# Second projection of a small ViT block by chunks, and a reordered tail: fillers, a divided tree path, other stores

## The chip, the cores and the metric

The kernel runs on one core of a Trainium2 chip (trn2). The metric is device time in microseconds (us), smaller is better. The profile is that of one execution. TensorE is called PE (PEld for its weight loads), VectorE DVE, ScalarE ACT, GpSimd POOL and SyncE SP; SP, ACT and POOL issue the DMAs.

## What is computed

64 images of 64 x 64 x 3 are cut into 16 patches each and projected to 192 features; a class token is put in front of every image, attention with 12 heads runs over the 17 tokens of an image, and a feed-forward layer follows that is a walk down a binary tree of 21 nodes, two residual layers in all. All is in float32.

```python
h = einsum('bnd,de->bne', patches(x), W) + b + pos_emb          # 768 -> 192
h = concatenate([cls_tok, h], axis=1)                           # 17 tokens
h = h + attention(layernorm(h), w_qkv, b_qkv, w_out, b_out)     # softmax(q k * scale + 1) v
n = layernorm(h)
logits = einsum('bsd,nd->bsn', n, weights_in)                   # 21 nodes
# ten steps: new_idx = clip(2 * idx + 1 + (logit[idx] > 0), 0, 20)
h = h + einsum('bsn,nd->bsd', gelu(logit at each visited node), weights_out)
```

## The kernel before

**Tiles and stages.** The 1024 patch tokens are eight tiles of 128 (0 to 7), and the 64 class tokens are a ninth (8, `TILES`). The front of the kernel works in four stages `s` of 16 images, two tiles `t` each. Each engine has one list of instructions in a fixed order, written out by hand at the end of its block (PE's is lines 952 to 1019); semaphores join them. There is no scheduler: what stands behind a waiting instruction on its engine waits too.

**Projections.** The patches of a stage are six chunks of 128 features (`KC`). `project_first` (L739 to L745) goes chunk by chunk with both tiles inside, since the loads come in four pieces; its two sums lie in two banks of PSUM. `project_patches(s)` (L747 to L758) does one tile after the other, and both sums share a bank. Stage 1's patches come in two halves of three chunks: SP loads one (L243, semaphore `in_x[1]`), ACT the other (L418, `in_x1b`). Tile 0 waits for the second half before its fourth chunk (L755, L756). A matmul in float32 is two records in the profile. Behind stage 1's projection PE turns the biases (L767 to L770, copied by ACT, `bias_copied`), takes the means of the tree's input weights (`mean_win`, L772), turns the output weights (`turn_wout`, L779, copied by ACT, `woT_copied`), turns the normalised tokens of stage 0 and goes on to the projection of stage 2.

**Middle.** Keys, queries, values, scores, softmax and output of the four stages follow, software-pipelined over PE, DVE and ACT; values go through DRAM and back (L216 to L239).

**Tail.** `TREES` (L184) puts the nine tiles into three groups: tiles 0 to 3, tiles 4 and 5, and tiles 6, 7 and 8. For each group DVE scales the logits (`scale_logits`, L627, after POOL's root `root2`), ACT takes the gelu (`gelus`), POOL (groups 0 and 1) or DVE (group 2) works out which nodes are on the path (`tree_path`, L186 to L204, small dependent steps), DVE multiplies both to coefficients (`coefficients`, L633), PE transposes them (`turn_coef`, L933), ACT copies the result (`copy_cT`, L409), and PE multiplies with the node weights (`tree_out`, L940 to L950): one matmul for each tile, of 32 rows, each tile of a group in another strip of 32 rows of the array. `finish` (L640) adds two tiles of the result to the residual, `finish_cls` (L643) the class tile's; each raises `fin_ready`. The class tile's matmul has 64 columns of weights instead of 128, and its result goes to bank 2, once the first addition has emptied it (L947).

The order in the tail is: PE `project_last(0)`, `project_last(1)`, `project_cls`, `turn_coef(0)`, `tree_out(0)`, `turn_coef(1)`, `turn_coef(2)`, `tree_out(1)`, `tree_out(2)`. DVE: last residuals and statistics, `scale_logits(1)`, `tree_path` of group 2, `scale_logits(2)`, `coefficients(1)`, `coefficients(2)`, then the additions of tiles 0 and 2, 1 and 3, 4 and 5, 6 and 7, and of the class tile (L716 to L731).

**Stores.** `store_patches(eng, done, t, h, s, n)` (L206) stores the half `h` of a tile's 64 partitions, for the even (`t` = 0) or odd tile of `n` stages. Each of the first two additions is followed by one store on SP and one on POOL, the third by four on ACT, the fourth by two on SP and two on POOL, and the class token's by one on SP (L263 to L273, L331 to L336, L470 to L473). SP's block ends when all have landed.

`idle_matmuls` (L735) are matmuls of zeros on 128 columns; before, eight of them stand at the start of PE's list.

## Time and profile before

| what | value |
|---|---|
| device time, median of 3 runs | 84.17 us (83.58 to 84.87) |
| the profiled execution's own device time | 84.23 us |
| its span, first to last instruction | 82.2 us |
| granted TensorE clock, mean share | 0.969 |
| busy: PE / PEld / DVE / ACT / POOL | 72.7 / 62.0 / 49.3 / 35.2 / 15.3 us |
| chain that ended last | PE 63%, DMA 13%, DVE 8%, SP's queue 5% |
| DMA | 7.42 MB in 17087 packets |

Device time covers the span and what lies around it, here 2.03 us. Busy times are the union of an engine's instructions; matmuls are pipelined, so the duration of one holds its way through the array. The chain is followed back from the last instruction to whatever released each step. The times of the rows below are us from the start of the span.

### The profile page before, as it was taken

To read this page: it belongs to the slowest core of one execution; us is meant where nothing else is said; L and a number is where in the kernel's file an instruction comes from. 1 tells how busy PE (TensorE), PEld (TensorE's weight loads), DVE (VectorE), ACT (ScalarE), POOL (GpSimd) and SP (SyncE) were. 2 spreads that over 40 slices of the span, in tenths; PEclk is the share of its full clock that TensorE was granted. 3 is DMA by queue.
4 is the path that set the end of the run, shared out by engine and by line. 5 is a ranking of instruction groups with operands and counts; after the bars stand their busy time and mean duration, and the time that the engine had idled before them with its cause. 6 is when DMAs were issued, how large, how long until landed. Compare 5 with 4: busy or idle time off the path is not lost.

```text
span 82.2 us, 2453 instructions
## 1 busy us (share of the span) xinstructions
PE 72.7 (88%) x999; PEld 62.0 (75%) x999; DVE 49.3 (60%) x146; ACT 35.2 (43%) x80; POOL 15.3 (19%) x48
## 2 busy tenths in 40 slices
PE   4998979999999999999999999999989999942800
PEld 4997958799698999888887899879887688521300
DVE  4600397910679425497859358785375886998720
ACT  0069950440001931915960973268846554033100
POOL 2000007130003303000000000000032731761750
PEclk9999999999999999999999999999999999999755
DMA  1899999910002352020353102043544000000284
GB/s 24 292 414 273 313 334 300 351 50 0 0 12 96 37 50 19 6 98 6 29 57 82 39 0 79 24 46 30 48 42 46 0 0 8 0 0 0 47 247 113
DMA packets 17087, 7.42 MB, mean 90 GB/s; under 512 B 13811, under 2 KB 16181, under 8 KB 17077
## 3 DMA queue, kind: packets, MB, share of 16 engines
q1 hardware_dynamic: 15780, 4.62, 25.9%
q10 hardware_dynamic: 1136, 2.36, 8.9%
q0 software_dynamic: 160, 0.30, 1.4%
q8 instruction: 8, 0.13, 0.7%
q14 instruction: 3, 0.02, 0.1%
HBM read 5.62 MB, written 1.65 MB: 88 GB/s over the span
## 4 chain that ended last, share of the span: by engine, by line
PE 63%; DMA 13%; DVE 8%; SPq 5%; ACTq 2%; issue 1%; ACT 1%; POOL 1%; POOLq 1%; DVEq 0%
PE ps L757 14%; PE ps L827 13%; DMA x_sb<-x_in 10%; PE ps L821 8%; PE ps L890 6%; PE ps L861 6%; SPq L228 5%; PE ps L910 4%; DMA vd<-v_scratch 3%; PE ps L874 3%; PE ps L810 2%; DVE stats L486 2%; PE ps L949 2%; PE ps L905 1%; PE ps L801 1%
## 5 line engine op out<-in xcount | busy, mean ns | idle before, releaser
L757 PE MATMUL ps<-first,x_sb 128*128 128x192 f32 x72 | 12.6, 329 | 0.6 <-DMA x_sb<-x_in 0.6
L757 PEld LDWEIGHTS ps<-first,x_sb 128*128 128x128 f32 x72 | 11.7, 196 | 0.9 <-DMA x_sb<-x_in 0.9
L827 PE MATMUL ps<-hnT,wqk 96*128 96x256 f32 (+3 forms) x48 | 11.5, 382 | 0.0
L827 PEld LDWEIGHTS ps<-hnT,wqk 96*128 96x128 f32 (+1 forms) x48 | 8.8, 189 | 1.4 <-issue 0.3
L372 ACT ACTIVATE kdb<-ps,small 64x256 f32<-64x256 f32 x16 | 6.2, 464 | 7.8 <-PE ps L827 7.8
L278 POOL TENSOR_TENSOR rstd<-ve,mhalf 128x2 f32<-128x2 f32 (+1 forms) x5 | 3.4, 684 | 26.1 <-DVE ve L495 26.1
L287 POOL TENSOR_TENSOR rstd<-ve,mhalf 128x2 f32<-128x2 f32 (+1 forms) x4 | 3.0, 744 | 28.2 <-DVE ve L495 28.2
L890 PE MATMUL ps<-vd,pT 102*32 102x102 f32 x256 | 7.3, 254 | 0.5 <-DMA vd<-v_scratch 0.3
L890 PEld LDWEIGHTS ps<-vd,pT 102*32 102x32 f32 x256 | 5.5, 109 | 2.0 <-issue 1.7
L910 PE MATMUL ps<-wox,oT 96*128 96x213 f32 (+1 forms) x32 | 6.8, 350 | 0.0
L399 ACT ACTIVATE oT<-ps 96x256 f32<-96x256 f32 x8 | 5.1, 637 | 3.9 <-PE ps L905 3.9
L394 ACT ACTIVATE pT<-ps 102x512 f32<-102x512 f32 x8 | 4.8, 598 | 4.5 <-PE ps L874 3.5
L821 PE MATMUL ps<-wvx,hnT 96*128 96x213 f32 (+1 forms) x32 | 6.6, 349 | 0.0
L523 DVE TENSOR_TENSOR hx<-ps,posbias 128x384 f32<-128x384 f32 x4 | 2.2, 558 | 7.2 <-PE ps L757 7.2
L362 ACT ACTIVATE hnT<-ps 96x512 f32<-96x512 f32 x4 | 2.4, 591 | 9.3 <-PE ps L810 9.2
L821 PEld LDWEIGHTS ps<-wvx,hnT 96*128 96x128 f32 (+1 forms) x32 | 5.7, 189 | 0.6 <-issue 0.5
L910 PEld LDWEIGHTS ps<-wox,oT 96*128 96x128 f32 (+1 forms) x32 | 5.5, 190 | 0.5 <-ACT oTc L400 0.3
L587 DVE TENSOR_REDUCE smax<-ps 128x48 f32<-128x816 f32 x4 | 4.0, 1006 | 2.9 <-PE ps L861 2.9
L346 ACT ACTIVATE vd<-idle 102x3072 f32<-102x3072 f32 x2 | 5.4, 2760 | 0.0
L579 DVE TENSOR_TENSOR kda<-ps,mask 128x512 f32<-128x512 f32 x8 | 5.1, 682 | 0.4 <-PE ps L827 0.4
L387 ACT ACTIVATE ex<-dif 128x408 f32<-128x408 f32 x8 | 4.3, 540 | 1.8 <-PE ps L874 1.8
L874 PE MATMUL ps<-small,ex 128*102 128x128 f32 x32 | 5.0, 279 | 0.0
(115 smaller groups left out, 124.1 us busy)
## 6 DMA issues: line engine op xcount, KB each, us to landing
x_sb<-x_in ACTq DMA_DIRECT2D x1, 768.0 KB, 10.1
x_sb<-x_in SPq DMA_DIRECT2D x1, 768.0 KB, 11.9
v_scratch<-v_sb SPq DMA_DIRECT2D x4, 192.0 KB, 2.1
vd<-v_scratch SPq DMA_DIRECT2D x24, 32.0 KB, 2.8
first<-first_in ACTq DMA_DIRECT2D x1, 448.0 KB, 6.1
first<-first_in SPq DMA_DIRECT2D x1, 448.0 KB, 5.6
x_sb<-x_in SPq DMA_DIRECT2D x1, 384.0 KB, 7.6
x_sb<-x_in ACTq DMA_DIRECT2D x1, 384.0 KB, 8.3
```

The lines of the kernel that those rows point to most:

```text
L346: sc.activation(vd[:, i, :, 0:C], idle[0:KR, 0:C].unsqueeze(1).to_broadcast([KR, 2 * SB, C]), ACT.Copy).then_inc(vd_zero, 1)
L372: sc.activation(patch_places(kdb[:, s, n]), by_image(qbB[64:P, 0:TOK]), ACT.Copy, scale=mask[0:64, n:n + 1])
L394: sc.activation(pT[:, i], pTB[i][0:KR].rearrange("p (g q) -> p g q", g=4), ACT.Copy).then_inc(pT_copied, 1)
L399: sc.activation(oT[0:C, :, s, i].rearrange("p c n b -> p c b n"), src[:, :, :, 1:NT], ACT.Copy)
L579: last = dve.tensor_tensor(kda[:, s].rearrange("p h (t b n) -> p h t b n", t=2, n=NT)[:, :, t, :, 1:], by_image(kaB[:, 0:TOK])[:, t].unsqu ...
L757: last = pe.matmul(embedB[s][:, t], patches[s][:, k, t:TOK:2], wtok[:, k], start=(k == 0), stop=(k == KC - 1))
L821: last = pe.matmul(valB[:, t], hnT[0:C + c, c, tokens(s) + t * P:tokens(s) + (t + 1) * P], wvx[0:C + c, c], start=(c == 0), stop=(c == 1))
L827: last = pe.matmul(dst[:, 0:n], wqk[0:C + c, c, col * P:(col + 1) * P], hnT[0:C + c, c, tokens(s):tokens(s) + n], start=(c == 0), stop=(c ...
L861: last = pe.matmul(scB[32 * j:32 * j + 32, q, g * QH * NT:(g + 1) * QH * NT], queries_at[base:base + 64, s, a:a + 32], keys_at[base:base + ...
L874: last = pe.transpose(pTB[i][0:KR, g * P:(g + 1) * P], ex[:, i, g], ident[:])
L890: last = pe.matmul(attB[i][32 * j:32 * j + 32, 2 * g + c], pT[:, i, 2 * g + c, 32 * j:32 * j + 32], vd[:, s % 2, 4 * (4 * g + j) + 2 * c + i],
L910: last = pe.matmul(dst, oT[0:C + c, c, s, t].rearrange("p n b -> p (n b)"), wox[0:C + c, c], start=(c == 0), stop=(c == 1))
```

## The change

- Stage 1's projection gets a function of its own, `project_second`: chunk by chunk, both tiles inside, the sums in banks 6 and 7 (`embedB[1]`). It waits for the first half of the patches, does three chunks of both tiles, waits for the second half and does the rest.
- Banks move with it: turned class tokens to bank 2, means to bank 0, turned output weights to bank 5, where the biases are too. `turn_wout` comes before `mean_win`. Stage 2's projection (bank 5) now waits for `woT_copied` beside `bias_copied`.
- The transpose of group 0's coefficients goes to bank 7 and stands between `project_last(0)` and `project_last(1)`; the wait for the last residual moves from it to `tree_out(0)`. The results of tiles 0 to 3 lie in banks 2 to 5 in order.
- Idle matmuls (fillers) into bank 1: three ahead of `tree_out(0)`, six ahead of `turn_coef(1)`, two ahead of `turn_coef(2)`.
- `tree_path` takes a function `between`, called after its second step down. DVE does in it, in the midst of group 2's path: the wait for tree 0, the addition of tiles 0 and 1, the scaling of group 2 and the coefficients of group 1. Group 2's coefficients now wait for the end of the path by a semaphore.
- `tree_out(2)` does the class tile first, with a semaphore of its own, then tiles 6 and 7. DVE's order is tiles 0 and 1, 2 and 3, 4 and 5, class tile, 6 and 7.
- A store now takes a half of the partitions of both tiles of one stage. SP: both halves of stages 0 and 1, one half of stages 2 and 3. POOL: the other half of stage 2 and the class tokens. ACT: the other half of stage 3. There are 9 stores instead of 13.

```diff
--- before.py
+++ after.py
@@ -116,9 +116,9 @@
         warm_gelu = sb("warm_gelu", [P, 1])
 
         ps = ctx.enter_context(nc.psum_tensor("ps", [P, 8, 512], fp32))
-        embedB = [ps[:, 3:5, 0:D]] + [ps[:, b, 0:2 * D].rearrange("p (t d) -> p t d", t=2) for b in (0, 5, 3)]
+        embedB = [ps[:, 3:5, 0:D], ps[:, 6:8, 0:D]] + [ps[:, b, 0:2 * D].rearrange("p (t d) -> p t d", t=2) for b in (5, 3)]
         idleB = ps[:, 2, 0:P]
-        clsTB, biasB, meanB, woTB, trB = ps[:, 7], ps[:, 5], ps[:, 6], ps[:, 2], ps[:, 1]
+        clsTB, biasB, meanB, woTB, trB = ps[:, 2], ps[:, 5], ps[:, 0], ps[:, 5], ps[:, 1]
         vclsB, w2B = ps[:, 1], ps[:, 5]
         valB = ps[:, 0, 0:2 * E].rearrange("p (t e) -> p t e", t=2)
         kaB, qaB, qbB = ps[:, 7], ps[:, 5], ps[:, 6]
@@ -129,9 +129,10 @@
         outB = ps[:, 4, 0:2 * E].rearrange("p (t e) -> p t e", t=2)
         lastB = [ps[:, 5, 0:E], ps[:, 2, 0:E]]
         clsoB = ps[:, 5, 0:E]
-        coefB = [ps[:, b, 0:P] for b in (5, 7, 6)]
-
-        treeB = [(2, 4, 3, 5), (0, 1), (6, 7, 2)]
+        coefB = [ps[:, b, 0:P] for b in (7, 7, 6)]
+        tailB = ps[:, 1, 0:P]
+
+        treeB = [(2, 3, 4, 5), (0, 1), (6, 7, 2)]
 
         in_x = [None] + [sem(f"in_x{s}") for s in range(1, ST)]
         in_x1b = sem("in_x1b")
@@ -183,7 +184,7 @@
 
         TREES = ((0, 4), (4, 2), (6, 3))
 
-        def tree_path(eng, after, g):
+        def tree_path(eng, after, g, between=None):
             t0, nt = TREES[g]
             T = slice(t0, t0 + nt)
             src = h2x[:, T, D:D + NI]
@@ -197,15 +198,17 @@
                                          side[:, T, a:a + n], ALU.mult)
             after(down(side[:, T, 0], 1, 2))
             after(down(path[:, T, 3:7], 3, 4))
+            if between is not None:
+                between()
             eng.tensor_tensor(ends[:, T], path[:, T, 7], path[:, T, 8], ALU.add)
             after(down(path[:, T, 7:NI], 7, NI - 7))
             eng.tensor_copy(path[:, T, NODES:TF - 1], path[:, T, NI:NODES - 1])
             after(eng.tensor_scalar(ends[:, T], ends[:, T], -1.0, 6.0, ALU.mult, ALU.add))
             return eng.tensor_tensor(path[:, T, TF - 1], ends[:, T], path[:, T, NODES - 2], ALU.subtract)
 
-        def store_patches(eng, done, t, h, s, n):
-            dst = out_patch[t::2, 2 * s + h:2 * (s + n):2]
-            eng.dma_start(dst, fin[64 * h:64 * h + 64, 2 * s + t:2 * (s + n):2]).then_inc(done, 16)
+        def store_patches(eng, done, s, h):
+            dst = out_patch[:, 2 * s + h].rearrange("(p t) d -> p t d", t=2)
+            eng.dma_start(dst, fin[64 * h:64 * h + 64, 2 * s:2 * s + 2]).then_inc(done, 16)
 
         @block.sync
         def _(sp):
@@ -260,16 +263,13 @@
             store_values(3)
             load_values(2)
             load_values(3)
-            for t in range(2):
-                sp.wait_ge(fin_ready, t + 1)
-                store_patches(sp, out_done, t, 0, 0, 2)
-            sp.wait_ge(fin_ready, 4)
-            for t in range(2):
-                store_patches(sp, out_done, t, 0, 3, 1)
-            sp.wait_ge(fin_ready, 5)
-            sp.dma_start(out_cls, fin[0:B, TILES]).then_inc(out_done, 16)
-            sp.wait_ge(out_done, 9 * 16)
-            sp.wait_ge(pool_out_done, 4 * 16)
+            for s in range(ST):
+                sp.wait_ge(fin_ready, s + 1 if s < 3 else 5)
+                store_patches(sp, out_done, s, 0)
+                if s < 2:
+                    store_patches(sp, out_done, s, 1)
+            sp.wait_ge(out_done, 7 * 16)
+            sp.wait_ge(pool_out_done, 2 * 16)
 
         @block.gpsimd
         def _(pool):
@@ -328,12 +328,10 @@
             path_of(1)
             root2(2)
             root2(3)
-            for t in range(2):
-                pool.wait_ge(fin_ready, t + 1)
-                store_patches(pool, pool_out_done, t, 1, 0, 2)
+            pool.wait_ge(fin_ready, 3)
+            store_patches(pool, pool_out_done, 2, 1)
             pool.wait_ge(fin_ready, 4)
-            for t in range(2):
-                store_patches(pool, pool_out_done, t, 1, 3, 1)
+            pool.dma_start(out_cls, fin[0:B, TILES]).then_inc(pool_out_done, 16)
 
         @block.scalar
         def _(sc):
@@ -467,10 +465,8 @@
             gelus(2)
             copy_cT(1)
             copy_cT(2)
-            sc.wait_ge(fin_ready, 3)
-            for t in range(2):
-                for h in range(2):
-                    store_patches(sc, out_done, t, h, 2, 1)
+            sc.wait_ge(fin_ready, 5)
+            store_patches(sc, out_done, 3, 1)
 
         @block.vector
         def _(dve):
@@ -717,24 +713,27 @@
             after(sums_last(2))
             spreads((6, 7, TILES), mv2, ve2, ve2_ready)
             scale_logits(1)
-            tree_path(dve, after, 2)
-            scale_logits(2)
-            coefficients(1)
+
+            def other_groups():
+                dve.wait_ge(pe_fin, 1)
+                finish(2, slice(0, 2))
+                scale_logits(2)
+                coefficients(1)
+            after(tree_path(dve, after, 2, other_groups))
             coefficients(2)
-            dve.wait_ge(pe_fin, 1)
-            finish(2, slice(0, 4, 2))
-            finish(4, slice(1, 4, 2))
+            finish(4, slice(2, 4))
             dve.wait_ge(pe_fin, 2)
             finish(0, slice(4, 6))
             dve.wait_ge(pe_fin, 3)
+            finish_cls()
+            dve.wait_ge(pe_fin, 4)
             finish(6, slice(6, 8))
-            finish_cls()
 
         @block.tensor
         def _(pe):
-            def idle_matmuls(n):
+            def idle_matmuls(n, bank=idleB):
                 for _ in range(n):
-                    pe.matmul(idleB, idle[:], idle[:], start=True, stop=True)
+                    pe.matmul(bank, idle[:], idle[:], start=True, stop=True)
 
             def project_first():
                 for i, (a, b) in enumerate(FIRST):
@@ -744,16 +743,23 @@
                             last = pe.matmul(embedB[0][:, t], patches[0][:, k, t:TOK:2], wtok[:, k], start=(k == 0), stop=(k == KC - 1))
                 last.then_inc(pe_h, 1)
 
+            def project_second():
+                for i, loaded in enumerate((in_x[1], in_x1b)):
+                    pe.wait_ge(loaded, 16)
+                    for k in range(3 * i, 3 * i + 3):
+                        for t in range(2):
+                            last = pe.matmul(embedB[1][:, t], patches[1][:, k, t:TOK:2], wtok[:, k], start=(k == 0), stop=(k == KC - 1))
+                last.then_inc(pe_h, 1)
+
             def project_patches(s):
                 pe.wait_ge(in_x[s], 16)
                 if s == 2:
                     pe.wait_ge(bias_copied, 1)
-                elif s == 3:
+                    pe.wait_ge(woT_copied, 1)
+                else:
                     pe.wait_ge(h_added, 1)
                 for t in range(2):
                     for k in range(KC):
-                        if (s, t, k) == (1, 0, 3):
-                            pe.wait_ge(in_x1b, 16)
                         last = pe.matmul(embedB[s][:, t], patches[s][:, k, t:TOK:2], wtok[:, k], start=(k == 0), stop=(k == KC - 1))
                 last.then_inc(pe_h, 1)
 
@@ -777,6 +783,7 @@
                 last.then_inc(pe_mean, 1)
 
             def turn_wout():
+                pe.wait_ge(in_wox, 32)
                 for f in range(2):
                     for c in range(2):
                         a = f * (D + 1) + c * C
@@ -933,8 +940,8 @@
             def turn_coef(g):
                 t0, nt = TREES[g]
                 pe.wait_ge(coef_ready, g + 1)
-                if g == 0:
-                    pe.wait_ge(h2_added, ST + 2)
+                if g == 1:
+                    pe.wait_ge(cT_copied, 1)
                 pe.transpose(coefB[g][0:TF * nt], coef[:, t0:t0 + nt].rearrange("p t f -> p (t f)"), ident[:]).then_inc(pe_cT, 1)
 
             def tree_out(g):
@@ -942,20 +949,23 @@
                 pe.wait_ge(cT_copied, g + 1)
                 if g == 0:
                     pe.wait_ge(in_wnode, 64)
-                for i in range(nt):
+                    pe.wait_ge(h2_added, ST + 2)
+                elif g == 2:
+                    pe.wait_ge(fin_ready, 1)
+                for i in (range(nt) if g < 2 else (2, 0, 1)):
                     r = rows(t0 + i)
-                    if (g, i) == (2, 2):
-                        pe.wait_ge(fin_ready, 1)
                     last = pe.matmul(ps[0:r, treeB[g][i], 0:D], cT[TF * i:TF * (i + 1), g, 0:r], wn[TF * i:TF * (i + 1)], start=True, stop=True)
+                    if i == 2 and g == 2:
+                        last.then_inc(pe_fin, 1)
                 last.then_inc(pe_fin, 1)
 
             pe.wait_ge(idle_set, 1)
             idle_matmuls(WARM)
             project_first()
-            project_patches(1)
+            project_second()
             turn_biases()
+            turn_wout()
             mean_win()
-            turn_wout()
             turn_hn(0)
             turn_cls()
             project_patches(2)
@@ -1009,11 +1019,14 @@
             project_out(2)
             turn_outputs(3, 1)
             project_last(0)
+            turn_coef(0)
             project_last(1)
             project_cls()
-            turn_coef(0)
+            idle_matmuls(3, tailB)
             tree_out(0)
+            idle_matmuls(6, tailB)
             turn_coef(1)
+            idle_matmuls(2, tailB)
             turn_coef(2)
             tree_out(1)
             tree_out(2)
```

## Rows read from the trace of the kernel before

**Rows 1.** The page's 40 slices: busy tenths of PE, granted clock in tenths.
```profile
PE   4998979999999999999999999999989999942800
...
PEclk9999999999999999999999999999999999999755
```

**Rows 2.** Stretch 16.7:59.8: length, busy PE, PEld, DVE, ACT, POOL, clock, DMA share.
```profile
16.70:59.80 43.10, 42.91 (x717) 37.79 (x716) 26.20 (x60) 20.39 (x54) 2.89 (x7) 1.00 0.23 37
```

**Rows 3.** Timeline of PE, three stretches: start us, duration us, instructions, idle before.
```profile
1.05 3.78 PE L737 MATMUL ps<-idle 128*128 128x128 f32 x16 [1.05 <-DVE idle L646]
...
9.49 1.14 PE L757 MATMUL ps<-first,x_sb 128*128 128x192 f32 x6
11.20 3.20 PE L757 MATMUL ps<-first,x_sb 128*128 128x192 f32 x18 [0.57 <-DMA x_sb<-x_in]
...
59.87 0.91 PE L890 MATMUL ps<-vd,pT 102*32 102x102 f32 x32 [0.26 <-DMA vd<-v_scratch]
```

**Rows 4.** The chain that ended last: start us, us, what.
```profile
2.87 8.29 DMA x_sb<-x_in
...
77.74 0.56 DVE fin L641
```

**Rows 5.** Timeline of all engines in the tail.
```profile
71.95 0.37 DVE L616 TENSOR_TENSOR h2x<-ps,hx 64x213 f32<-64x213 f32 x1
...
72.47 0.30 PE L938 MATMUL ps<-small,coef 128*128 128x128 f32 x1 [0.56 <-DVE h2x L616]
...
73.14 0.61 PE L949 MATMUL ps<-wn,cT 32*128 32x192 f32 x8 [0.37 <-ACT cT L412]
...
73.34 0.86 POOL L287 TENSOR_TENSOR rstd<-ve,mhalf 128x3 f32<-128x3 f32 x1 [0.68 <-DVE ve L495]
...
74.08 0.16 DVE L200 TENSOR_TENSOR ends<-path 128x3 f32<-128x3 f32 x1
...
74.65 0.17 DVE L204 TENSOR_TENSOR path<-ends,path 128x3 f32<-128x3 f32 x1
74.73 0.22 DVE L630 TENSOR_TENSOR lgs<-h2x,rstd 128x63 f32<-128x63 f32 x1
74.86 0.22 DVE L638 TENSOR_TENSOR coef<-gel,path 128x64 f32<-128x64 f32 x1
...
75.39 0.26 DVE L638 TENSOR_TENSOR coef<-gel,path 128x96 f32<-128x96 f32 x1 [0.30 <-ACT gel L407]
...
75.56 1.58 DVE L641 TENSOR_TENSOR fin<-ps,h2x 128x384 f32<-128x384 f32 x3
...
78.22 0.34 DVE L644 TENSOR_TENSOR fin<-ps,h2x 64x192 f32<-64x192 f32 x1
```

**Rows 6.** Timeline of SP's DMA issues in the tail.
```profile
76.14 0.67 SPq L208 DMA_DIRECT2D out_patch<-fin  x1
...
76.85 0.62 SPq L208 DMA_DIRECT2D out_patch<-fin  x1
...
79.50 0.59 SPq L270 DMA_DIRECT2D out_cls<-fin  x1
```

**Rows 7.** Stores, us from issue to landing: line L208, then by size.
```profile
DMA to landing us min/median/max: 2.2/2.4/3.0
...
out_patch<-fin SPq DMA_DIRECT2D x2, 96.0 KB, 2.5
...
out_cls<-fin SPq DMA_DIRECT2D x1, 48.0 KB, 2.3
```

**Rows 8.** The page's costliest groups: form xcount, busy us, mean ns, idle.
```profile
L757 PE MATMUL ps<-first,x_sb 128*128 128x192 f32 x72 | 12.6, 329 | 0.6 <-DMA x_sb<-x_in 0.6
```

**Rows 9.** Timeline of PE's weight loads (PEld) in trees 1 and 2.
```profile
76.37 0.30 PEld L949 LDWEIGHTS ps<-wn,cT 32*128 32x128 f32 x4
76.90 0.20 PEld L949 LDWEIGHTS ps<-wn,cT 32*64 32x64 f32 x2 [0.23 <-issue]
```

**Rows 10.** Stretch 77.0 to 77.2 us, columns as in rows 2.
```profile
77.00:77.20 0.20, 0.20 (x2) 0.09 (x2) 0.14 (x1) 0.00 (x0) 0.20 (x1) 0.58 0.00 0
```

## The prediction

> **What bounds the kernel now.** I read the page by slices first. TensorE (PE) is busy in nine tenths or more of nearly every slice up to about 72 us and thins out behind that; its granted clock stands at the full level until the last three slices [rows 1]. Then the stretches: between 16.7 and 59.8 us PE is busy 42.91 of 43.10 us [rows 2]. So up to 71.9 us the kernel is bound by PE, and a gap on PE that closes early moves everything behind it. Then the timeline of PE at the second projection, lines L757: six records (three matmuls of two records each) from 9.49 us, then nothing until 11.20, when the second half of that stage's patches has landed, then 18 records [rows 3]. Last the chain of waits and the timeline of the tail. From 71.95 us the end is a chain of small operations, mostly on VectorE (DVE): last residual, statistics, the tree of group 2, the coefficients, then transpose, tree matmuls, the last addition and its stores [rows 4, 5]. The program ends when the last store has landed: that of the class tokens, issued at 79.50 and landed 2.3 us later [rows 6, 7]. So there are three places to look at: the gap at 10.5 us, the chain from 71.95 to the last addition at 77.74, and the queue of DMA issues between that addition and 79.50.
>
> All times below are on the clock of the profiled execution of before (span 82.2, device time 84.23, so 2.03 lie around the span). The median of the three runs is 84.17, almost the same, so I take no correction for it.
>
> **Part 1, the second projection.** The records follow each other every (1.14 - 0.33) / 5 = 0.16 us, 0.33 being the length of a single record, drain included [rows 3, 8]. The three matmuls of the first tile with the first three chunks are issued by 9.49 + 6 x 0.163 = 10.47; PE then stands until 11.20. That is 0.73 us (the row's own 0.57 counts from the modelled end of the last record). After the change six matmuls, both tiles with three chunks, need only the first half: 9.49 + 12 x 0.163 = 11.45, which is later than 11.20, so the wait is gone, and 12 records more end at 13.40 instead of 14.13. Gain 0.73, if the transfer lands as it did: its chain piece is 8.29 us long from the issue at 2.87 [rows 4], and it may be 0.25 later before it is seen. Nothing is added: as many matmuls of the same form. They now alternate between two banks, as those of the first projection (L744) already do. I bound that from both sides by 0 to 0.1. What is next late on PE: the transposes of biases and of the output weights, whose inputs are there (PE waited for neither), and the third projection, which now also waits for the copy of the output weights on ScalarE (ACT). Turning the weights before the mean, not after, brings that copy some 0.4 forward beside the 0.73, and it has 0.5 in hand. Cost 0, at worst one such copy, 0.5. DVE comes to the addition for stage 1 as soon as it is through with the normalised class tokens, 0.4 earlier instead of 0.73; its result is not needed by PE for another six us. Since PE is then full to 59.8 [rows 2], and the value loads that it meets there start from PE's and DVE's own results, I let the whole 0.73 reach the tail. Bounds: 0 and 0.73; I take 0.73, which is what a PE with 0.2 us of idle time in 43 should give.
>
> **Part 2, the first group of coefficients and the fillers on PE.** The transpose of group 0 moves into PE's queue between the two last output tiles. It is one record of 0.11 to 0.31, in a place where PE waits for ACT anyway: cost 0 to 0.1. It and its copy on ACT no longer stand behind 72.47, after the last residual. Tree 0 waits for the last residual, 71.95 + 0.38 = 72.33 [rows 5]. Ahead of it stand three fillers. A filler is two records of 128 columns; records of that width follow each other every 0.11 at the full clock (half of the 0.22 that the 16 warm-up records in 3.78 us take [rows 3] at the low one), so 0.22 a filler. Three behind the class projection, issued until 71.75, end at 72.4: that costs tree 0 at most 0.1, and tree 0 ends at about 73.05 instead of 73.75. Six more end at 74.35, and PE's next work, the transpose of group 1, can't begin before 74.95: 0.6 in hand. Two more behind it end at 75.5, and group 2's coefficients come at 75.84: 0.3 in hand. So the fillers cost nothing at the full clock. What they can give: the clock fell to its low level at about 77.0 us, in the midst of the last two records (0.58 in the 0.2 us from there) [rows 10]. If it stays up, these take 0.33 and a spacing of 0.26 instead of 0.48 and more: the last record ends about 0.25 earlier. Bounds 0 to 0.3; I take 0.25.
>
> **Part 3, the tree of group 2 is divided.** DVE holds, behind the second step, so where L200 now starts, 74.08 [rows 5]: the wait for tree 0 (over by 73.1, so nothing), the addition for tiles 0 and 1, some 0.47 to the next issue (three in 1.58 with 0.55 each are 0.51 apart, a small wait in it), the scaling of group 2, 0.13, and the coefficients of group 1, 0.13. The scaling needs the root of POOL, there at 74.20. So: addition 74.08, scaling 74.55, coefficients 74.68 to 74.90 instead of 74.86 to 75.08, and the rest of the tree starts at 74.81 instead of 74.08. It then takes, as before, from L200 to L204's end 0.74: until 75.55, and the coefficients of group 2, which must now wait for it, 75.59 to 75.84 instead of 75.39 to 75.65. One addition (0.5) has been moved into the chain in front of them, two small instructions out of the space behind, and ACT's activations no longer have to be waited for (0.30 of idle time goes): net 0.20 later. The transpose starts at 75.89, tree 1 at 76.13, until 76.73 (76.54 before).
>
> **Part 4, the class tile first in tree 2.** Before, two matmuls of 32 x 128 ran side by side (weights from 76.37), and the class tile's, 32 x 64, only from 76.90, when the pair was through: PEld sat 0.23 with the label issue, though its semaphore had been given long before [rows 9]. The four of tree 0, all 32 x 128, did run side by side: eight records in 0.61 [rows 5]. So a change between the two forms costs a drain, some 0.09 beyond the 0.16 of the record before. The new order has this twice: tree 1 (32 x 128), class tile, pair. Class tile from 76.65, its end and pe_fin at 77.23; pair from 77.17, end 77.76. Bounds for the last end: 77.3 (all side by side) and 77.76; I take 77.76, as the row shows the drain.
> The Trainium skill, "TensorEngine Tiling (Array Packing)", section Tiling Modes, Key Properties, says that changing the tiling mode, not just the tile, drains TensorE. By that rule the class tile between two pairs is the worst place for it; the row agrees, and without the rule the sum below would end 0.1 to 0.4 earlier.
> DVE then: tiles 2 and 3 at 75.76 to 76.31, tiles 4 and 5 at 76.77 to 77.32, class token 77.27 to 77.61, tiles 6 and 7 at 77.80 to 78.36. The last of the big additions was at 77.74 to 78.30, the class token's 78.22 to 78.56 [rows 4, 5]. So for all of parts 2 to 4 together DVE ends only 0.20 earlier (78.36 for 78.56).
>
> **Part 5, the stores.** Before, SP issued from 76.14; the next store of two tiles' halves followed at 76.85, so 0.71 each, and behind the addition of tiles 6 and 7 there were three issues in a row, the last at 79.50 [rows 6]. After: tiles 0 and 1 go out twice at about 74.7 and 75.4, beside DVE's work. Tiles 2 and 3 at 76.35 and 77.06, tiles 4 and 5, one half, at 77.77 (the other on POOL, from 77.6, with the class token behind it at 78.5), and the last half at max(78.40, 77.77 + 0.71) = 78.48; ACT issues the other half at 78.40. Stores land 2.2 to 3.0 after their issue, median 2.4, and those of 96 KB 2.5 on SP [rows 7]. Two of 96 KB together at the end, with POOL's beside them: I take 2.6. End 78.48 + 2.6 = 81.05 instead of 79.50 + 2.3 = 81.80. Gain 0.75; bounds 78.2 + 2.2 = 80.4 (1.4) and 78.7 + 3.0 = 81.7 (0.1). The SP queue is what makes this insensitive: the last store can't be issued before 78.48, whether tree 2 ends 0.4 earlier or not, since three issues follow the addition of tiles 2 and 3.
>
> **Sum.** 84.23 - 0.73 - 0.75 = 82.75 us.
>
> **Rivals.**
> A, a larger gain. The class tile and the pair need no drain or the fillers give more, the stores are issued every 0.62 (their own length) and land in 2.3: SP 76.35 + 3 x 0.62 = 78.2, end 80.5, gain 1.3, time 84.23 - 0.73 - 1.3 = 82.2. For it: half of the stores are out early, so fewer share the DMA engines. Against it: the 0.71 between the two rows of SP, and the idle 0.23 at the class tile.
> B, the early 0.73 does not reach the end. Another wait of fixed time takes it: value loads (PE waited 0.26 for them at 59.87 [rows 3]), or ACT's copy of the output weights before the third projection. Time 84.23 - 0.75 = 83.5. Against it: the loads are released by what PE and DVE finished, so they come earlier too.
> C, slower than before. The fillers stand in PE's queue in front of the two transposes. If the clock is at the low level there, six of them take 12 x 0.22 = 2.7: from 73.3 to 76.0, where group 1 is wanted at 74.95; two more 0.5, group 2's transpose at 76.9 instead of 75.9, tree 1 and 2 at double spacing (0.52) end at 79.8, the last addition at 80.4, landing 83.0: 84.23 - 0.73 + 1.2 = 84.7. It turns to a loss from the point where the last store lands more than 0.73 later than before, after 82.5, so where its addition ends after 79.9. For it: the clock did fall in the tail. Against it: it held through two slices in which PE was busy four and two tenths [rows 1], and the fillers raise that.
> D, the fillers don't hold the clock. Only 0.3 for the last records; SP's queue hides most of it: 82.75 + 0.2 = 82.95, inside the forecast's own range.
>
> **How the numbers follow.** Forecast with D 0.52 (82.3 to 83.3), A 0.20, B 0.18, C 0.06, and 0.04 for anything else. A measurement of this kernel (83.58 to 84.87 in three runs) can tell about 2%: below 82.5 and above 85.9. Faster: most of A and a third of the forecast, 0.36. Slower: half of C and a little of the rest, 0.05. Same: 0.59. The range goes from below A, 81.8, to beyond B, 84.0, and leaves C out.
>
> **What would show it.** PE's records of the second projection without a gap, the transposes of the biases from 13.6 instead of 14.3, the first wait for value loads about 0.7 earlier (right for part 1; if that stretch comes at the same time, B). In the tail, taken from the end of the class residual: tree 0 at once behind it, coefficients of group 2 starting 3.2 to 3.3 us after that end, the granted clock full until the last tree matmul, the class tile alone before the pair with two idle spots of about 0.1 (if the three start within 20 ns, part 4 was wrong). SP's last three issues 0.7 apart without a wait, and the last landing about 2.7 us after the last addition. A wait of the transposes for fillers, or a last store that waits longer than 3 us, would make the forecast wrong.

## The result, and the profile after

| | before | after |
|---|---|---|
| device time, median | 84.16 us (83.58 to 84.87, 4 runs) | 82.00 us (81.85 to 82.21, 4 runs) |
| ratio to before, 95% interval | | 0.975 (0.971 to 0.979) |
| profiled execution: device time, span, what lies around it | 84.23, 82.2, 2.03 us | 82.21, 80.4, 1.81 us |
| mean granted TensorE clock | 0.969 | 0.993 |

The kernel became 2.5% faster. The forecast was 82.75 with a range of 81.8 to 84.0: the direction was right and the time is inside, 0.75 us below the central value and close to rival A's 82.2. Medians here are over all runs; the ratios leave out executions more than 1.5% above a kernel's fastest.

Three marks of the two profiled executions show where the 2.02 us between them came from.

| mark | before | after | gained so far |
|---|---|---|---|
| PE starts to turn the biases | 14.34 | 13.10 | 1.24 |
| DVE starts the class tokens' residual | 71.95 | 70.33 | 1.62 |
| span ends | 82.2 | 80.4 | 1.8 |
| device time (adds what lies around the span) | 84.23 | 82.21 | 2.02 |

So the front gave far more than the 0.73 of the forecast. Behind the last mark of it, the tail gave 0.2 in the span and another 0.2 around it, instead of 0.75. The page's slices of after, to be held beside [rows 1]:

```profile
PE   4998999999999999999999999999999899998800
...
PEclk9999999999999999999999999999999999999997
```

PE's clock no longer falls before the work is over. The timeline of PE at the second projection, after (beside [rows 3]):

```profile
9.11 4.06 PE L751 MATMUL ps<-first,x_sb 128*128 128x192 f32 x24
13.10 0.91 PE L775 MATMUL ps<-small 128*1 128x128 f32 x8
```

24 records without a gap: 4.06 us, where before 1.14 and 3.20 stood with a wait between them. And the chain of after now goes back, at its start, to another transfer than that of [rows 4]:

```profile
1.18 5.17 DMA first<-first_in
...
6.39 2.88 PE ps L743 x16
```

The columns are start, length and what. The front now hangs on the first patches and weights, no longer on the second half of stage 1. In this execution they were there early enough for the first projection to end 0.38 us sooner (9.11 for 9.49 is the start of the next one). In the old order it would have been lost in the wait for the second half, which ended at 10.9 to 11.2 in the four profiled kernels with that order (before, runs 1, 3 and 9); now it counts.

The tail of after, timeline of all engines (beside [rows 5]):

```profile
70.33 0.37 DVE L612 TENSOR_TENSOR h2x<-ps,hx 64x213 f32<-64x213 f32 x1
...
73.96 0.26 DVE L634 TENSOR_TENSOR coef<-gel,path 128x96 f32<-128x96 f32 x1
...
74.62 0.27 ACT L410 ACTIVATE cT<-ps 96x128 f32<-96x128 f32 x1 [0.69 <-PE ps L945]
...
75.04 0.19 PEld L957 LDWEIGHTS ps<-wn,cT 32*64 32x64 f32 x2 [0.23 <-ACT cT L410]
...
75.50 0.30 PEld L957 LDWEIGHTS ps<-wn,cT 32*128 32x128 f32 x4 [0.28 <-issue]
...
76.15 0.56 DVE L637 TENSOR_TENSOR fin<-ps,h2x 128x384 f32<-128x384 f32 x1 [0.17 <-PE ps L957]
```

Counted from the start of the class residual: group 2's coefficients at 3.63 (before 3.44, so 0.19 later; 0.20 was forecast), the last addition ends at 6.38 (before 6.61, so 0.23 earlier; 0.20 was forecast). Weight loading is idle twice, 0.23 and 0.28, ahead of the class tile and behind it. The first is labelled with ACT's copy of group 2, which ended at 74.89; how much of it is the change of form is worked out below (part 4). Then the stores. SP's last issue is at 76.73, 6.40 behind the residual where before's was at 7.55. SP was free at 76.54 and issued 0.02 behind the end of the addition (76.15 + 0.56), so the addition held this store back and not the queue. But this is how long they took from issue to landing, after (beside [rows 7]):

```profile
out_patch<-fin SPq DMA_DIRECT2D x6, 96.0 KB, 2.3
out_patch<-fin POOLq DMA_DIRECT2D x1, 96.0 KB, 2.5
out_patch<-fin ACTq DMA_DIRECT2D x1, 96.0 KB, 3.3
out_cls<-fin POOLq DMA_DIRECT2D x1, 48.0 KB, 2.6
```

SP's row is the median of six; its last store took 2.9. Issued 1.15 us earlier, the last store to land, ACT's, took 3.3 us instead of 2.3. That took back 1.0 of it.

### The profile page after: what moved, and what is told of

It is laid out like the page before. It is cut to its first block, busy times and chain, and to the rows that moved or that the text cites. A ratio compares the mean times of both kernels' runs of the same rounds, so it can differ in the third digit from the quotient of the medians.

```text
span 80.4 us, 2496 instructions
## 1 busy us (share of the span) xinstructions
PE 74.0 (92%) x1021; PEld 63.9 (79%) x1021; DVE 49.2 (61%) x146; ACT 35.3 (44%) x80; POOL 14.1 (18%) x46
## 4 chain that ended last, share of the span: by engine, by line
PE 76%; DVE 9%; DMA 6%; issue 1%; POOL 1%; ACT 1%; POOLq 1%; SPq 0%
PE ps L834 13%; PE ps L763 10%; PE ps L897 8%; PE ps L828 8%; DMA first<-first_in 6%; PE ps L868 6%; PE ps L917 6%; PE ps L881 5%; PE ps L751 5%; PE ps L912 4%; PE ps L743 4%; PE ps L817 2%; DVE stats L482 2%; PE ps L808 1%; PE ps L775 1%
## 5 line engine op out<-in xcount | busy, mean ns | idle before, releaser
L763 PE MATMUL ps<-first,x_sb 128*128 128x192 f32 x48 | 8.3, 329 | 0.0
L763 PEld LDWEIGHTS ps<-first,x_sb 128*128 128x128 f32 x48 | 7.8, 196 | 0.1
L736 PE MATMUL ps<-idle 128*128 128x128 f32 x38 | 6.7, 338 | 1.0 <-DVE idle L642 1.0
L736 PEld LDWEIGHTS ps<-idle 128*128 128x128 f32 x38 | 6.1, 246 | 1.6 <-DVE idle L642 1.0
```

The source lines that it names most:

```text
L736: pe.matmul(bank, idle[:], idle[:], start=True, stop=True)
L763: last = pe.matmul(embedB[s][:, t], patches[s][:, k, t:TOK:2], wtok[:, k], start=(k == 0), stop=(k == KC - 1))
```

## The experiments

Twelve kernels ran, in three sets; a set shares the runs of the kernel before, on one chip (sets 1 and 2 on the same one). Where the medians and the ratios say different things, both are given; 0.01 of the ratio is 0.84 us. "Alone" is the kernel before with one part of the change, "undone" the changed kernel without it.

| run | set | median us | before's median | ratio to before (95%) |
|---|---|---|---|---|
| second projection undone | 1 | 82.80 | 84.37 | 0.988 (0.981 to 0.995) |
| second projection alone | 1 | 83.50 | 84.37 | 0.995 (0.991 to 1.000) |
| stores alone | 1 | 83.94 | 84.37 | 1.000 (0.996 to 1.005) |
| fillers undone | 1 | 82.85 | 84.37 | 0.987 (0.981 to 0.992) |
| changed kernel again | 2 | 82.31 | 84.23 | 0.974 (0.969 to 0.979) |
| class tile last | 2 | 82.09 | 84.23 | 0.972 (0.967 to 0.977) |
| path undivided | 2 | 83.02 | 84.23 | 0.983 (0.978 to 0.987) |
| no stores on POOL | 2 | 82.03 | 84.23 | 0.971 (0.966 to 0.977) |
| fillers alone | 3 | 83.62 | 84.24 | 0.995 (0.991 to 0.999) |
| class tile last, no stores on POOL | 3 | 81.81 | 84.24 | 0.974 (0.968 to 0.979) |
| the same, stores balanced | 3 | 81.71 | 84.24 | 0.972 (0.967 to 0.977) |
| last stores with little beside them | 3 | 81.94 (one run) | 84.24 | |

**1. Second projection undone.** The changed kernel, tile by tile in stage 1 again.

```diff
-                for i, loaded in enumerate((in_x[1], in_x1b)):
-                    pe.wait_ge(loaded, 16)
-                    for k in range(3 * i, 3 * i + 3):
-                        for t in range(2):
-                            last = pe.matmul(embedB[1][:, t], ...
+                pe.wait_ge(in_x[1], 16)
+                for t in range(2):
+                    for k in range(KC):
+                        if (t, k) == (0, 3):
+                            pe.wait_ge(in_x1b, 16)
+                        last = pe.matmul(embedB[1][:, t], ...
```

> The changed kernel with the second projection tile by tile again (old waits, new banks, new tail). Theory 1: the closed gap on PE is worth 0.73 us and the rest of the 1.6 us by which the last residual came earlier is luck of the loads in that execution; so 82.0 + 0.7 = 82.7, and PE shows a gap of about 0.7 between the third and fourth matmul of the second projection. Rival: chunk order brings the whole 1.2 to 1.6 (a longer wait goes too, at the biases or at the value loads); then 83.2 to 83.6.

Measured 82.80, so 0.8 above the 82.00 of the first measurement and 0.5 above the changed kernel in set 2: theory 1 by the medians. The ratios differ by more, 0.988 against 0.975 and 0.974, which is 1.1 us, between theory 1 and the rival. The changed kernel did not run in this set, so its size is known only to a few tenths. In the profile the wait is larger than 0.73. Timeline of PE in this run:

```profile
9.08 1.22 PE L752 MATMUL ps<-first,x_sb 128*128 128x192 f32 x6
11.22 3.20 PE L752 MATMUL ps<-first,x_sb 128*128 128x192 f32 x18 [0.92 <-DMA x_sb<-x_in]
14.36 0.91 PE L776 MATMUL ps<-small 128*1 128x128 f32 x8
```

The first projection was as early as in the profile of after (9.08), and still the biases came at 14.36, as before: the wait swallowed it. Of the 14.36 - 13.10 = 1.26 us to after, a part is the load: the second half of the patches landed at 11.18 here and at 10.87 in after. In run 9, old order too, it landed at 10.89. Timeline of PE there:

```profile
10.94 3.20 PE L759 MATMUL ps<-first,x_sb 128*128 128x192 f32 x18 [0.63 <-DMA x_sb<-x_in]
14.06 0.91 PE L771 MATMUL ps<-small 128*1 128x128 f32 x8
```

So at about equal loads the chunk order brings 14.06 - 13.10 = 0.96 us at this place.

**2. Second projection alone.**

```diff
-            project_patches(1)
-            turn_biases()
-            mean_win()
-            turn_wout()
+            project_second()
+            turn_biases()
+            turn_wout()
+            mean_win()
```

with the banks and the waits that go with it.

> The kernel before with only the second projection by chunks and the moved banks; tail as before. Theory 1: 84.16 - 0.73 = 83.4. Rival (whole early gain 1.6): 82.6. If the two halves add up, this and the run with the second projection undone give 84.16 + 82.0 together.

Measured 83.50, 0.87 below the median of before in the same set: theory 1's 0.73, about. By the ratio it is 0.4 (0 to 0.8), so by itself this run proves little; together with run 1 it does, though not the size to better than a few tenths. Its two halves, 83.50 and 82.80, add to 166.3, against 84.37 + 82.0 = 166.4. The profiled execution was this kernel's longest (85.57), and it shows what late loads do. Timeline of PE:

```profile
8.52 2.88 PE L744 MATMUL ps<-first 128*128 128x192 f32 x16 [1.45 <-DMA first<-first_in]
11.23 4.06 PE L752 MATMUL ps<-first,x_sb 128*128 128x192 f32 x24
```

Here the first projection's load came some 1.7 us later than in before, and the second projection starts at 11.23 and goes through. The old order would not have been spared: the second half landed only at 12.22, and 18 records of 0.17 us behind that would have brought the biases at about 15.4 (an estimate), not earlier than the 15.23 of this run. The rest of this execution's length is the clock, which fell 2.3 us behind its class residual (72.58), before group 1's transpose had started. The stretches of this run, columns as in [rows 2]:

```profile
74.58:76.58 2.00, 0.68 (x2) 0.28 (x2) 1.59 (x10) 0.64 (x3) 0.24 (x1) 0.57 0.00 0
```

The ten records of trees 1 and 2 took 2.48 us at the low level, in before 1.76.

**3. Stores alone.**

```diff
-            for t in range(2):
-                sp.wait_ge(fin_ready, t + 1)
-                store_patches(sp, out_done, t, 0, 0, 2)
...
+            for s in range(ST):
+                sp.wait_ge(fin_ready, s + 1)
+                store_patches(sp, out_done, s, 0)
+                if s < 2:
+                    store_patches(sp, out_done, s, 1)
```

and the additions in the order 0 1, 2 3, 4 5, 6 7, class tile.

> The kernel before with only the stores of tile pairs (and the additions in pairs 0 1, 2 3; class token still last in DVE's order). Theory 1: SP's last issue comes about 1 us earlier, but the last two stores of 96 KB share the DMA engines with POOL's and take 3.3 us instead of 2.3 to land, so the tail gains only 0.2 to 0.4: 83.8 to 84.0. Rival (issues are what counts, landing 2.4 to 2.6): 84.16 - 0.75 = 83.4.

Ratio 1.000 (0.996 to 1.005): nothing, less than theory 1 had. The first half of the theory was wrong too: SP's last issue did not come 1 us earlier, it stands 7.45 behind the class residual (7.55 in before). Timeline of SP, then of DVE:

```profile
75.58 3.88 SPq L208 DMA_DIRECT2D out_patch<-fin  x6
```

```profile
77.23 0.56 DVE L634 TENSOR_TENSOR fin<-ps,h2x 128x384 f32<-128x384 f32 x1 [0.64 <-PE ps L942]
```

Six issues stand in one row of 3.88 us, because the first addition is ready only at 75.6; they end at 79.46, and the data of the last has been there since 77.79. The SP queue is the bound, as it was before. ACT's 96 KB landed in 2.6 here, not in 3.3, though POOL's two stores ran here as well.

**4. Fillers undone.**

```diff
             project_cls()
-            idle_matmuls(3, tailB)
             tree_out(0)
-            idle_matmuls(6, tailB)
             turn_coef(1)
-            idle_matmuls(2, tailB)
             turn_coef(2)
```

> The changed kernel without the eleven filler matmuls of the tail. Theory 1: the clock falls in the last tree matmuls or just behind, the last addition comes 0 to 0.3 later: 82.0 to 82.3. Rival 1: the fillers only cost PE's queue time and nothing falls: 82.0 or 0.1 less. Rival 2: the clock is low from tree 1 on: 82.8 or more.

Measured 82.85: 0.85 above the first measurement of the changed kernel, 0.54 above that of set 2; by the ratios 1.0 us. Rival 2 was the nearest. Two stretches of this run, whose class residual starts at 70.47; columns as in [rows 2], the clock is the number behind the engines:

```profile
72.47:74.47 2.00, 0.36 (x2) 0.17 (x2) 1.86 (x11) 0.65 (x3) 0.24 (x1) 0.84 0.01 3
74.47:76.47 2.00, 2.00 (x7) 0.88 (x7) 0.91 (x2) 0.27 (x1) 0.00 (x0) 0.50 0.60 134
```

The clock falls before 74.47, while PE has almost nothing to do, and all of trees 1 and 2 runs at the low level (1.2 instead of 2.4 GHz). The timeline of PE has their ten records:

```profile
74.79 2.78 PE L957 MATMUL ps<-wn,cT 32*128 32x192 f32 x10
```

2.78 us for what takes 1.58 at the full level in the same order:

```profile
74.52 1.58 PE L957 MATMUL ps<-wn,cT 32*128 32x192 f32 x10
```

(that row is from the timeline of after). So trees 1 and 2 end 1.2 us later in this execution, and the loss reaches the stores in full: the last addition ends at 78.17 and SP and ACT both issue their last store at 78.20, 7.73 behind the class residual instead of 6.40. The two stores then landed in 2.2 and 2.5 us instead of 2.9 and 3.3, which gave some of it back.

**5. The changed kernel again**, without an edit, as reference of set 2.

> The changed kernel unchanged, as the reference of this set: 82.0 within 0.2, spread of a few tenths, the granted clock full in the whole tail.

82.31 with 81.89 to 83.47: above what was expected by 0.1, with one run far out (83.47). In the profile the clock stayed full until the last tree matmul was over. The ratio agrees with the first, 0.974 and 0.975. Differences under 0.3 us between the kernels of this set are not shown by the medians alone.

**6. Class tile last.**

```diff
-                for i in (range(nt) if g < 2 else (2, 0, 1)):
+                for i in range(nt):
...
-            finish_cls()
-            dve.wait_ge(pe_fin, 4)
             finish(6, slice(6, 8))
+            dve.wait_ge(pe_fin, 4)
+            finish_cls()
```

> The changed kernel with the class tile behind tiles 6 and 7 again, in tree 2, in DVE's order and in the stores. Theory 1 (a change of matmul form drains the array; last stores of 96 KB take 3.3 us to land): one drain less, the last big addition 0.4 earlier, SP's and ACT's last stores issued 0.3 to 0.4 earlier, the class token's 48 KB last and landing in 2.5: 81.6 to 81.8. Rival 1 (only when the last byte is asked for counts, DVE's total is the same): 82.0 within 0.1. Rival 2 (the order of the change is the better one, since the small store is last): 82.2 to 82.4.

82.09, 0.2 below the reference, intervals overlapping: inconclusive as a time. In the profile the last big addition ends 5.85 behind the class residual (6.38 in after), 0.5 earlier, as theory 1 had it; but the class token's store, now the last, is issued at 6.50 and lands in 2.8. What the profile shows besides is the drain. Weight loads of trees 1 and 2:

```profile
74.94 0.73 PEld L957 LDWEIGHTS ps<-wn,cT 32*128 32x128 f32 x8
75.90 0.19 PEld L957 LDWEIGHTS ps<-wn,cT 32*64 32x64 f32 x2 [0.22 <-issue]
```

The pairs of trees 1 and 2 now stand in one row, and there is one labelled idle spot instead of two. The row still has a pause of 0.13 in it, from 75.24 to 75.37, ahead of tree 2: that is the wait for ACT's copy, which ends at 75.32.

**7. Path undivided.**

```diff
-            def other_groups():
-                dve.wait_ge(pe_fin, 1)
-                finish(2, slice(0, 2))
-                scale_logits(2)
-                coefficients(1)
-            after(tree_path(dve, after, 2, other_groups))
+            tree_path(dve, after, 2)
+            scale_logits(2)
+            coefficients(1)
             coefficients(2)
+            dve.wait_ge(pe_fin, 1)
+            finish(2, slice(0, 2))
             finish(4, slice(2, 4))
```

> The changed kernel with group 2's path undivided: DVE does the first addition behind the three coefficients. Theory 1: coefficients of group 2 come 0.2 earlier, tree 2 ends 0.2 earlier, but DVE has one addition more behind, so the last addition ends at the same time or up to 0.2 later and SP's stores bunch up at the end: 82.0 to 82.4. Rival (the last matmul sets the end, the addition hides in the wait for it): 81.8.

83.02, 0.7 above the reference: more than either theory had. The last addition is not late, but SP is. Timeline of DVE's end, then of SP:

```profile
76.56 0.56 DVE L637 TENSOR_TENSOR fin<-ps,h2x 128x384 f32<-128x384 f32 x1 [0.18 <-PE ps L955]
```

```profile
75.12 4.15 SPq L211 DMA_DIRECT2D out_patch<-fin  x6
```

Again six issues in one row, until 79.27, for data complete at 77.12. With the path divided the first pair is stored from 73.04 on, and SP waits for data at the end. So the divided path pays because it opens the store queue sooner (first issue 2.7 us behind the start of the class residual instead of 4.2), not through DVE's own sum: the last addition ends 6.18 behind the residual here and 6.38 in after. By this run and run 3 the new stores pay only together with it.

**8. No stores on POOL.** ACT issues stage 2's half and the class tokens ahead of its last store.

```diff
-            pool.wait_ge(fin_ready, 3)
-            store_patches(pool, pool_out_done, 2, 1)
-            pool.wait_ge(fin_ready, 4)
-            pool.dma_start(out_cls, fin[0:B, TILES]).then_inc(pool_out_done, 16)
...
+            sc.wait_ge(fin_ready, 3)
+            store_patches(sc, out_done, 2, 1)
+            sc.wait_ge(fin_ready, 4)
+            sc.dma_start(out_cls, fin[0:B, TILES]).then_inc(out_done, 16)
             sc.wait_ge(fin_ready, 5)
```

> The changed kernel with POOL's two stores issued by ACT instead, ahead of its last one; same bytes. Theory 1 (the last stores take 3.3 us since POOL's stores, whose packets took up to 0.25 us each, hold the DMA engines): last landing 0.3 to 0.6 earlier, 81.4 to 81.7. Rival (what counts is the bytes on the 16 engines and ACT's third issue in a row comes 0.2 later): 82.0 to 82.3.

82.03, 0.28 below the reference, intervals overlapping. The landings are as theory 1 had them, but not only POOL's part has changed: five stores that were asked for within 0.9 us (from 75.93) are now asked for within 1.35.

```profile
out_patch<-fin SPq DMA_DIRECT2D x6, 96.0 KB, 2.3
out_patch<-fin ACTq DMA_DIRECT2D x2, 96.0 KB, 2.3
out_cls<-fin ACTq DMA_DIRECT2D x1, 48.0 KB, 2.2
```

No store takes more than 2.4 us, where the two profiled executions of the changed kernel had 3.3 and 3.2 for ACT's. From the class residual (70.44) to the end of the span (79.9) it is 9.5 us instead of 10.1. That the medians show only half of this stays open; ACT's last issue comes 0.4 later in exchange.

**9. Fillers alone.**

```diff
             project_cls()
+            idle_matmuls(3, tailB)
             turn_coef(0)
             tree_out(0)
+            idle_matmuls(6, tailB)
             turn_coef(1)
+            idle_matmuls(2, tailB)
             turn_coef(2)
```

> The kernel before with only the eleven fillers in the tail (three ahead of the transpose of group 0). Theory 1 (without fillers the clock falls somewhere between the first tree and the last, mostly earlier than in the profile of before): 84.3 - 0.6 to 0.9 = 83.4 to 83.7, the clock full until the last tree matmul, the last one 5.5 us behind the start of the class residual, and a smaller spread than before's 83.2 to 85.9. Rival (the prediction's 0.25): 84.0 to 84.1.

83.62 against 84.24, ratio 0.995 (0.991 to 0.999): theory 1, not the prediction's 0.25. The clock stays up past the last tree matmul, as this row from the stretches behind its class residual (71.30) shows, and the last matmul ends 5.5 us behind it (before 5.75, in the profile in which the clock fell late). The spread did not shrink (83.20 to 85.03, before 83.30 to 84.66), so that part of the expectation was wrong: the clock is not the only thing that varies.

```profile
75.30:77.30 2.00, 1.53 (x12) 0.78 (x10) 1.61 (x4) 0.27 (x1) 1.49 (x2) 1.00 0.20 41
```

**10. Class tile last and no stores on POOL**: runs 6 and 8 together.

```diff
-            pool.wait_ge(fin_ready, 3)
-            store_patches(pool, pool_out_done, 2, 1)
...
+            sc.wait_ge(fin_ready, 3)
+            store_patches(sc, out_done, 2, 1)
+            sc.wait_ge(fin_ready, 4)
+            store_patches(sc, out_done, 3, 1)
+            sc.wait_ge(fin_ready, 5)
+            sc.dma_start(out_cls, fin[0:B, TILES]).then_inc(out_done, 16)
```

> The changed kernel with the class tile last in tree 2, DVE and stores, and with ACT issuing the three stores that POOL had or that were last: stage 2's half, stage 3's half, class tokens. Theory 1 (the two gains of the last set, 0.2 and 0.3, add, since one is on DVE and one in the transfers): 81.5 to 81.8, stores landing in 2.2 to 2.5. Rival (both took the same slack, SP's queue then sets the end): 82.0.

**11. The same with balanced stores.** ACT takes stage 1's second half too, SP the class tokens.

```diff
-                if s < 2:
+                if s < 1:
                     store_patches(sp, out_done, s, 1)
+            sp.wait_ge(fin_ready, 5)
+            sp.dma_start(out_cls, fin[0:B, TILES]).then_inc(out_done, 16)
```

> As the run before, and stage 1's second half goes to ACT, the class tokens to SP, so that SP has no queue when stage 3's half comes. Theory 1 (SP's queue holds stage 3's store back by 0.4 with the class tile last): 0.1 to 0.3 less than the run before, 81.3 to 81.6. Rival (landing of the class tokens is last in both): the same as the run before within 0.1.

81.81 is at the edge of what was expected; 81.71 is 0.1 above theory 1 of run 11, and its rival (the same within 0.1) fits. No store took more than 2.5 us in either. They have the lowest medians of all, 0.2 to 0.6 below the two of the changed kernel, but their ratios to before, 0.974 and 0.972, are no better than its 0.974 and 0.975. A version that certainly beats the changed kernel was not shown. Between the two the step is 0.1, which is nothing here.

**12. The last stores with little beside them.** The stores of stage 2 and of the class tokens are left out.

```diff
-            for s in range(ST):
+            for s in (0, 1, 3):
                 sp.wait_ge(fin_ready, s + 1 if s < 3 else 5)
```

and POOL's two stores are gone.

> The changed kernel without the stores of stage 2 and of the class tokens (left out of the output), so that the last two stores of 96 KB have the DMA engines nearly to themselves. Theory 1 (their 3.3 us come from sharing with POOL's and stage 2's packets): they land in 2.3 to 2.5 us. Rival (two simultaneous issues of 96 KB from SP and ACT cost 3.2 by themselves): 3.1 to 3.3.

Landings of this run:

```profile
out_patch<-fin SPq DMA_DIRECT2D x5, 96.0 KB, 2.3
out_patch<-fin ACTq DMA_DIRECT2D x1, 96.0 KB, 2.5
```

The rival is out: two stores of 96 KB issued at the same moment from SP and ACT (77.23 and 77.24) don't take 3.2 us by themselves. That leaves what else is in flight. The eleven profiles with the new form of stores, by what ACT's last 96 KB took:

| what POOL did | runs | ACT's last 96 KB, us |
|---|---|---|
| issued a store within 0.1 us of ACT's | after, 5, 1, 7 | 3.3, 3.2, 3.2, 3.4 |
| issued stores 0.2 before and 0.6 behind it | 6 | 2.9 |
| issued none within 0.5 us of it | 3, 4 | 2.6, 2.5 |
| no stores | 8, 10, 11, 12 | 2.3, 2.3, 2.5, 2.5 |

So POOL's stores alone don't make it 3.3: they were there in runs 3 and 4 too. The long landings came where SP, ACT and POOL all asked for a store within 0.2 us. SP and ACT alone at the same moment gave 2.5 (runs 11 and 12). Whether the rest is POOL's queue, or a third store in that moment whoever asks for it, was not separated.

## Why the prediction was right, and where it was not

**Part 1, the second projection: right in mechanism, mis-sized in the profile.** The gap closed as described, no copy on ACT and no shared bank cost anything, and the gain reached the tail (PE busy 41.40 of 41.40 us between 16.7 and 58.1 of after). The term was 0.73; in the profiled executions it measured 1.24, of which about 0.96 is the order at loads like those of after (run 1), and the rest is the second half of the patches, which landed at 10.87 instead of 11.16. I took the end of the first projection from one execution, 9.49, as fixed; the old order was insensitive to it, the new one is not. Over many executions the part is worth 0.5 to 0.9 by the medians and 0.4 to 1.1 by the ratios (runs 1 and 2), around the forecast's number. The rest of the 1.62 at the class residual, 0.38, arose in the middle: the wait of 0.26 for the value loads [rows 3] has no row in after. No run isolates this; the stretch from the biases to the class residual took 57.61 us in before, 57.23 in after and 56.95 in run 1, kernels that are equal there, so I count it as chance, not as part of the change. Rival B (the gain is lost on the way) did not occur.

**Part 2, the fillers: the term was mis-sized by two to three, and the path that should have hidden it was wrong.** I bounded it by 0 to 0.3 and took 0.25, from the two last records of before, where the clock happened to fall at 77.0 [rows 10]; the sum has no term for it beyond the 0.20 by which DVE ends earlier, since part 5 and rival D let SP's queue hide it. Undone they cost 0.5 to 0.85 (1.0 by the ratios), alone they brought 0.4 to 0.6. In the profile of before the clock fell 5.1 us behind the class residual. With the same tail on PE it fell 5.0 behind it in run 3 and 2.3 behind it in run 2, and 3.4 behind it in run 4, whose tail is the changed one without fillers. Before's mean granted clock in its 51 executions of the three sets is 0.941 to 0.970, with a median of 0.953; the profiled one has 0.969, a value of 0.968 or more occurs in eight, and these have a median of 83.4 us where the others have 84.4. (The mean also counts the low level at the start, and the profiled execution took 84.23 all the same, so it is a sign and no proof.) So before's profile showed a late fall: a row shows where the clock fell once, not where it falls. And SP's queue hid nothing: in after and in run 4 the last stores were issued 0.02 to 0.03 behind the last addition, so what the fillers save on PE reaches the last issue; only the landings gave some of it back in run 4's profile. The working time of the fillers in PE's queue was right: in after the transposes of groups 1 and 2 start 0.06 and 0.05 behind their coefficients, as the one of group 1 did in before (rival C did not occur).

**Part 3, the divided path: right in its sum, wrong in what it is good for.** The coefficients came 0.19 later (0.20), and the additions went as laid out. I booked it as a loss that the rest makes up; run 7 shows it worth 0.7, through SP.

**Part 4, the drain: right in the end of the last matmul, one spot partly another wait.** The last tree matmul ended when it was forecast: 5.77 behind the class residual (77.76 - 71.95 = 5.81). Of the idle spot of 0.23 ahead of the class tile, 0.13 stands in run 6 too, where the form does not change there and only ACT's copy is waited for; 0.1 is left for the change. The 0.28 behind the class tile has no such wait. The rule of the Trainium skill, "TensorEngine Tiling (Array Packing)", section Tiling Modes, says that changing the tiling mode drains TensorE; the rows of after and of run 6 agree: a change between 32 x 128 and 32 x 64 leaves an idle spot each time, and between trees of one form only the 0.13 of the copy is left. The prediction says that without the drain its sum would end 0.1 to 0.4 earlier. By its own part 5 it would not, as SP's last issue there is held by the queue at 78.48.

**Part 5, the stores: the step that failed.** "Two of 96 KB together at the end, with POOL's beside them: I take 2.6." The issue was 1.15 earlier (forecast 1.02, with 0.71 for an issue that came every 0.57 to 0.65), and the landing took 3.3, beyond the 3.0 of the bound and beyond the 3 us that the prediction named as its own sign of being wrong. The gain of 0.75 for the tail became 0.2 in the spans of the pair of profiles. With POOL's stores on ACT and the issues further apart it is 2.3 (run 8); which of the two does it stays open. "The last store can't be issued before 78.48" was wrong too, by the faster issues: the addition held it, not the queue. And "half of the stores are out early" was true only with the divided path (runs 3 and 7).

**Sum.** By medians: part 1 0.5 to 0.9, fillers 0.4 to 0.85, path and stores together about 0.7, in all 1.6 to 2.4, measured 2.16. The forecast's 1.48 fell short mainly by the fillers. That it still came near is in part luck: the store landings, sized too short, and the fillers, sized too small, offset each other. The time of rival A, 82.2, came out by half of A's conditions: issues at 0.62 and more from the fillers, but with the drain and with landings of 3.3 instead of 2.3. Part of the gain, 0.2, lies outside the span, where the prediction took 2.03 as unchanged.

## What to carry to other kernels

A wait for a transfer hides every change in the work ahead of it; when the wait is removed, the gain depends on when that work ends, and both differ from one execution to the next. Look at the issue queue of the last stores before counting what an engine's reordering saves: an edit that costs its engine 0.2 us can be worth 0.7 by letting the first stores go 1.5 us earlier. And where the granted clock falls in a sparse stretch, one profile is one draw: price such a term from the whole stretch, not from the records behind the fall.

## What was not expected of the hardware

- **Three stores asked for at once land late.** The same 96 KB from ACT took 3.2 to 3.4 us where SP, ACT and POOL all issued a store within 0.2 us, 2.5 to 2.9 where POOL's were further off, and 2.3 to 2.5 without stores on POOL. In the tail of after POOL's queue carried 0.15 MB in 80 packets, ACT's 0.10 MB in 144. Whether the larger packets, the queue itself or the bytes in that moment is the cause was not tried. The Trainium skill, "DMA: Bandwidth & Descriptors", section Issuing engines are not separate DMA queues, says that transfers of all issuing engines run on the same 16 DMA engines and interleave, and that several issuers only save issue time. The landings agree that stores from different engines share something; here that cost ACT's up to 0.8 us.
- **The time around the span depends on the kernel.** Profiled device time less span is 2.03 to 2.07 in the three kernels with the old thirteen stores (before, second projection alone, fillers alone) and 1.74 to 1.82 in the eleven others, which have six or nine. In the other executions of the sets it is 2.00 to 2.13 and 1.73 to 1.88. Some 0.25 us of the change's gain lies where no trace shows it. Since the kernel with six stores has 1.74, hardly less than those with nine, it does not go by their number; the cause is open.
- **The clock's fall moves.** With the same sparse tail on PE it fell 5.1 and 5.0 us behind the class residual in before and run 3 and 2.3 us behind it in run 2; with the fillers it never fell before the last tree matmul, in ten profiles. This was not expected at its size; the prediction had the fall at one place.
